# A GAT layer's destination logits: loaded as four rows and spread by two TensorE products, instead of eight broadcast loads

## The chip, the core and the metric

The kernel runs on one core of one Trainium2 chip. The core has TensorE (PE, matrix products into PSUM), VectorE (DVE), ScalarE (ACT), GpSimd (POOL) and SyncE (SP, which here only issues DMAs); 16 DMA engines move data between its memories and HBM. SBUF and PSUM have 128 partitions. The metric is the device time of one execution in microseconds (us).

## The reference

A graph of 12,500 nodes with 32 features and 400,000 edges, sorted by destination. Three graph attention (GAT) layers, a residual and a layer norm, then a message passing step with a two-layer MLP on each edge, a maximum over each node's edges, a residual and a layer norm. One GAT layer:

```python
h = (x @ W.T).reshape(n, heads, ch)
a_s = (h * att_s[None]).sum(-1)
a_d = (h * att_d[None]).sum(-1)
logits = jax.nn.leaky_relu(a_s[src] + a_d[dst], neg_slope)
m = jax.ops.segment_max(logits, dst, num_segments=n)
m = jnp.where(jnp.isfinite(m), m, 0.0)
ex = jnp.exp(logits - m[dst])
denom = jax.ops.segment_sum(ex, dst, num_segments=n)
alpha = ex / (denom[dst] + 1e-16)
out = jax.ops.segment_sum(alpha[:, :, None] * h[src], dst, num_segments=n)
return out.reshape(n, heads * ch) + bias
```

The change is about `a_d[dst]`: for each edge and each of two heads, the destination node's logit.

## The kernel before

**Tiling.** The edge list is cut into four quarters, and each quarter into 196 chunks of 512 edges (the last two have 352 and 320). A chunk tile is 128 partitions x 512: partition 32q + f holds feature f of quarter q's edges, so each half of 16 partitions belongs to one head (heads of 16 channels). A layer is a pass over the 196 chunks, written as a first group of NB = 4 chunks, a hardware loop over groups of four, and a last group; the same pass with other work (the MLP) follows the three layers. Between the passes a node stage turns the sums into the node features and the tables of the next layer.

**Sums per node.** Edges of a node lie side by side, so DVE works with scans along the 512 edges. `r` is a row with +2^126 where an edge continues its node and -2^126 where a new node starts. PE spreads it over the partitions (`restart_row`, into `p_r`, two banks), and ACT copies it to `r_sb`. The node stage writes each node's two destination logits to `aux` in HBM at the node's first edge; everywhere else `aux` holds -2^126. The scan `adf` = max(min(r, last), ad) then carries the logit from the first edge over the node's others (line 1461).

**The load of it, before.** `load_gat` on SP's queue issues, per chunk, eight DMAs (line 427): for each quarter and head the 512 pairs of `aux` are broadcast to 16 partitions of `ad[b]`, with an offset of one element for the second head, so that the wanted value is every second element from 0. With `load_r` that makes 72 per chunk on the semaphore `ld`.

**Features of the source.** POOL gathers them from `table` in HBM, 128 rows per indirect DMA (line 658), into one of four `g` buffers; 13 of the 16 groups of a full chunk come so. The other three ("picks", SEL = 3) are made by PE: one product of 448 columns (line 756) and 14 (line 759) with one-hot weights that ACT computes (lines 972 and 980), and DVE reduces each into `g` (`picked`, line 1442). DVE transposes `g` into `h_sb` (`turn`, line 1452), and PE makes of it the source logits `p_as` (`source`, line 780).

**Order.** The order on each engine is the written one. DVE, per chunk n: `logits(n)` (lines 1470 to 1481), then `lead(n + 1)` (`turn` and the scan adf), the reduces of picks 0 and 1 of chunk n + 2, `sums(n)` (lines 1488 to 1498), and the reduce of pick 2 of chunk n + 2. In the last group the order is `logits(n)`, the reduces of picks 0 and 1 of n + 2, `sums(n)`, `lead(n + 1)`, the reduce of pick 2 of n + 2. PE, per chunk n: `source(n - 1)`, pick 2 of n, `front(n)` (the restart row), picks 0 and 1 of n + 1. Engines wait for each other by counting semaphores (`need(eng, E[name], value)`); a pick waits for its one-hot weights (`oh`) and for DVE to have read the bank it writes (`red`).

Of the kernel before, what the change touches and what calls it, by code (L numbers as in the profile page):

```python
# [18 lines left out]
N_NODES, N_EDGES, F = 12500, 400000, 32  # L19
HID = 64  # L20
P = 128
# [52 lines left out]
def build(nc, I, out):  # L74
# [3 lines left out]
    with ctx:  # L78
# [66 lines left out]
        same_head = [sb(f"same_head{h}", [P, P]) for h in (1, 2)]  # L145
        w_node = [sb(f"w_node{l}", [P, 4, ROW]) for l in range(3)]
# [13 lines left out]
        with nc.sbuf_tensor("nodebuf", [P, 2 * TU * L], fp32) as nodebuf:  # L160
# [98 lines left out]
        p_r, p_as = bank[0:2], bank[3]  # L259
# [76 lines left out]
        def _(eng):  # L336
# [76 lines left out]
            def load_gat(layer, v, b):  # L413
                n = layer * NC + v
                need(eng, E["adf"], n - 1)
                tick(eng, "tickl")
                c = cols(v)
                at, rest = (v, NF) if not isinstance(v, int) or v < NF else (NQ * first(v), 1)
                for q in range(NQ):
                    for h in range(2):  # L420
                        if rest == 1:
                            row = bass.AP(tensor=aux.tensor, offset=(at + q * c) * 2 + h, ap=[[1, 2 * c]])
                        else:
                            rows = bass.AP(tensor=aux.tensor, offset=q * L * 2 + h, ap=[[NQ * L * 2, NF], [1, 2 * L]])
                            row = rows[v, :] if isinstance(v, int) else rows[bass.ds(v, 1), :].rearrange("v k -> (v k)")
                        p0 = q * F + h * F // 2
                        eng.dma_start(ad[b][p0:p0 + F // 2, 0:c, :].rearrange("p e h -> p (e h)"), row.partition_broadcast(F // 2)).then_inc(E[f"ld{b}"], 16)
                load_r(v, b, E[f"ld{b}"])
# [150 lines left out]
        def _(eng):  # L579
            eng.memset(ident[:, :], 0.0).then_inc(S["blk"], 1)  # L580
            for o, pattern, base, mult in ((riota, [[BLK, SAMPLES]], 0, 0), (kid_last[:, :], [[BLK * P, KT]], BLK - 1, BLK),
# [6 lines left out]
            eng.memset(same_head[1][:, :], 1.0)  # L588
            eng.memset(same_head[0][:, :], 0.0).then_inc(S["blk"], 1)
# [7 lines left out]
                              base=0, pattern=[[-1, NQ], [0, F]], channel_multiplier=1).then_inc(S["blk"], 1)  # L597

# [94 lines left out]
        def _(eng):  # L693
# [68 lines left out]
            for layer in range(3):  # L762
# [3 lines left out]
                def front(i, k):  # L766
                    v, b = i * NB + k, k % 2
                    n = v + layer * NC
                    need(eng, E[f"ld{b}"], (v - b) * 72 + (layer * NC * 72 + 144))
                    need(eng, E["mn"], n - 1)  # L770
                    tick(eng, "tickt")
                    restart_row(b, cols(i, k)).then_inc(E["pr"], 1)
# [9 lines left out]
                def first_picks(i, k):  # L782
                    for c in range(2):
# [882 lines left out]
```

## Time and profile before

| | |
|---|---|
| median of three runs | 13,883.89 us (13,883.64 to 13,887.03) |
| the profiled execution | 13,887.03 us; its span 13,885.3 us |
| busy: PE, DVE, ACT, POOL | 10,954.3 us (79%), 11,138.1 (80%), 6,980.5 (50%), 10,370.9 (75%) |
| HBM read, written | 853.16 MB, 351.12 MB |
| granted PE clock over the span | 0.849 |

Busy time of PE is that of products that overlap in its pipeline. Where the layers run, in the slices of the page, PE is busy at 8 tenths or more, DVE at 8, POOL at 7, and the granted clock is at 8; in the MLP pass, the last quarter, the clock is at 9. POOL's busy time does not contain the time in which it issues: the gathers stand one behind the other with 0.3 us between them. In a row of a timeline the columns are start (us), duration (us), engine, line, operation, output<-inputs, shape, count, and in brackets the engine's idle time before it with what ended it. SPq is SP's queue.

### The profile page before, as it was taken

What the parts mean: (1) busy time and instruction counts of PE and PEld (TensorE: products, weight loads), DVE (VectorE), ACT (ScalarE), POOL (GpSimd) and SP (SyncE); (2) the same over time, 40 slices, a digit from 0 to 9 for tenths busy, and PEclk for the clock granted to TensorE, in tenths of its full rate; (3) what the DMA queues carried; (4) which work ended last, traced back from release to release, by engine and by line L of the source; (5) the groups of instructions that cost most, each with busy time, mean ns of one, the idle gap of its engine ahead of it and who ended that gap; (6) DMA issues with size and microseconds to landing.
All of it is one profiled execution on the core that took longest, in us unless ns stands there. A gap on an engine that the chain in (4) does not pass through costs nothing. (4 is left out here: it accounts for less than half of the span.)

```text
span 13885.3 us, 178338 instructions
## 1 busy us (share of the span) xinstructions
PE 10954.3 (79%) x39950; PEld 7721.2 (56%) x39950; DVE 11138.1 (80%) x14344; ACT 6980.5 (50%) x12615; POOL 10370.9 (75%) x10975
## 2 busy tenths in 40 slices
PE   3888888886488888888648888888856999999995
PEld 2655555654356565555435655555534666666663
DVE  6988888887588888888758888888875777777777
ACT  4555555554355555555335555555543444454452
POOL 6777777776777777777677777777767777777777
PEclk6888888887688888888768888888877999999997
DMA  3443334333233333333223333333322333333332
GB/s 99 116 111 110 110 108 111 111 107 85 48 76 77 75 77 76 76 77 76 56 50 75 77 76 76 77 75 77 76 59 82 105 102 103 104 102 105 102 103 68
DMA packets 842585, 1206.26 MB, mean 87 GB/s; under 512 B 303462, under 2 KB 544012, under 8 KB 841868
## 3 DMA queue, kind: packets, MB, share of 16 engines
q1 hardware_dynamic: 377820, 755.18, 18.0%
q0 software_dynamic: 351504, 224.57, 10.4%
q10 hardware_dynamic: 113184, 225.69, 4.4%
q8 instruction: 23, 0.38, 0.0%
q14 instruction: 54, 0.44, 0.0%
HBM read 853.16 MB, written 351.12 MB: 87 GB/s over the span
## 5 line engine op out<-in xcount | busy, mean ns | idle before, releaser
L658 POOL DMA_INDIRECT g<-table,idx x7611 | 7183.0, 944 | 2339.4 <-issue 2319.3
L759 PE MATMUL bank<-tab,oh 128*128 128x448 f32 x24696 | 6379.9, 417 | 0.0
L759 PEld LDWEIGHTS bank<-tab,oh 128*128 128x128 f32 x24696 | 5243.5, 219 | 1003.0 <-issue 557.6
L658 POOL DMA_INDIRECT g<-tablex,idx x2537 | 2394.4, 944 | 773.4 <-issue 773.4
L972 ACT ACTIVATE nodebuf<-nodebuf,key_at 128x384 bf16<-128x384 f32 x5488 | 2862.3, 602 | 31.8 <-DMA nodebuf<-digit 6.7
L780 PE MATMUL bank<-h_sb,w_as 128*128 128x512 f32 x1176 | 897.2, 854 | 1473.2 <-DVE h_sb L1452 1472.7
L759 PE MATMUL bank<-tab,oh_x 128*128 128x448 f32 x8232 | 1832.5, 373 | 0.0
L980 ACT ACTIVATE oh<-nodebuf 128x896 fp32r<-128x896 bf16 x1764 | 1613.4, 946 | 79.6 <-PE bank L759 16.3
L759 PEld LDWEIGHTS bank<-tab,oh_x 128*128 128x128 f32 x8232 | 1503.7, 188 | 224.1 <-issue 117.8
L1004 ACT ACTIVATE xw<-xw 128x512 f32<-128x512 f32 (+1 forms) x588 | 341.3, 580 | 2388.0 <-DVE xw L1481 2388.0
L1452 DVE STREAM_TRANSPOSE h_sb<-g 128x512 f32<-128x512 f32 (+1 forms) x588 | 613.8, 1044 | 830.3 <-DMA g<-table,idx 830.3
L869 ACT ACTIVATE r_sb<-bank 128x512 f32<-128x512 f32 (+2 forms) x784 | 467.1, 596 | 1411.3 <-PE bank L749 1397.4
L780 PEld LDWEIGHTS bank<-h_sb,w_as 128*128 128x128 f32 x1176 | 215.5, 230 | 1692.3 <-DVE h_sb L1452 1303.5
L756 PE MATMUL bank<-mcoef,nodebuf 3*128 3x448 bf16 x2352 | 914.8, 389 | 250.5 <-DVE g L1442 164.4
L1442 DVE TENSOR_REDUCE g<-bank 128x32 f32<-128x448 f32 x1764 | 1004.2, 594 | 108.7 <-PE bank L759 108.7
L1090 ACT ACTIVATE d_b<-bank,b_hid 128x512 f32<-128x512 f32 x196 | 134.4, 686 | 1592.3 <-DVE bank L1565 1592.3
L756 PEld LDWEIGHTS bank<-mcoef,nodebuf 3*128 3x128 bf16 x2352 | 219.9, 93 | 1232.7 <-issue 998.9
L1560 DVE STREAM_TRANSPOSE pc<-g 128x416 f32<-128x416 f32 x196 | 175.3, 894 | 758.1 <-DMA g<-tablex,idx 743.9
L1461 DVE TENSOR_TENSOR_SCAN adf<-bank,adf,ad 128x512 f32<-128x512 f32 (+1 forms) x588 | 712.1, 1211 | 85.5 <-ACT r_sb L869 85.5
L1477 DVE TENSOR_TENSOR_SCAN mb<-r_sb,mb,xw 128x512 f32<-128x512 f32 (+1 forms) x588 | 751.2, 1278 | 20.7
L1492 DVE TENSOR_TENSOR_SCAN s_b<-pc,s_b,xw 128x512 f32<-128x512 f32 (+1 forms) x588 | 750.4, 1276 | 20.8
L1488 DVE TENSOR_TENSOR_SCAN d_b<-pc,d_b,xw 128x512 f32<-128x512 f32 (+1 forms) x588 | 736.6, 1253 | 5.5 <-ACT pc L1005 5.2
(258 smaller groups left out, 11794.2 us busy)
## 6 DMA issues: line engine op xcount, KB each, us to landing
ad<-aux SPq DMA_DIRECT2D x4656, 64.0 KB
state<-o_sb ACTq DMA_DIRECT2D x582, 288.0 KB, 2.1
nodebuf<-keys SPq DMA_DIRECT2D x784, 192.0 KB
g<-table,idx POOLq DMA_INDIRECT x7611
auxx<-wide SPq DMA_DIRECT2D x97, 1056.0 KB
xd_in<-auxx SPq DMA_DIRECT2D x194, 512.0 KB
xe_t<-in_edge_attr SPq DMA_DIRECT2D x196, 256.0 KB
vmax<-o_sb ACTq DMA_DIRECT2D x194, 256.0 KB
```

Of the source, the lines that this page charges most:

```text
L658: eng.indirect_dma_start(o, None, t[:, :], bass.IndirectOffsetOnAxis(ap=idx[k][:, j:j + 1], axis=0)).then_inc(e_g[k][j // (W // 2)], 16)
L756: eng.matmul(o, ms[b_][:, at], mcoef[:, :], start=True, stop=False)
L759: last = eng.matmul(o, hot[:, b, at], tab[:, a, b, :], start=False, stop=(b == NN - 1 and a == 1))
L780: eng.matmul(p_as[:, 0:c], w_as[layer][:, :], h_sb[b][:, 0:c], start=True, stop=True).then_inc(E["pas"], 1)
L972: last = eng.activation(far[:, b, :], kb[b_], ACT.Square, scale=-1.0, bias=key_at[:, b:b + 1])
L980: eng.activation(hot[:, :, at], far[:, :, at], ACT.Relu, scale=-2.0, bias=1.0).then_inc(E["oh"], 1)
L1442: v_.tensor_reduce(view(g[k], c * F, [[1, F]]), view(p_sel[(k + c) % 2], 0, [[TN, F], [1, TN]]), AX.X, ALU.max)\
L1452: v_.transpose(view(h_sb[b], 0, [[1, w], [w, SQ]]), view(g[k], 0, [[F, w], [1, F]])).then_inc(E["tin"], 1)
L1461: v_.tensor_tensor_scan(adf[b][:, 0:c], p_r[b][:, 0:c], view(ad[b], 0, [[2, c]]), adf[1 - b][:, e - 1:e], ALU.min, ALU.max).then_inc(E["ad ...
L1477: v_.tensor_tensor_scan(mb[b][:, 1:c + 1], r_sb[b][:, 0:c], xw[:, 0, 0:c], mb[b][:, 0:1], ALU.min, ALU.max).then_inc(E["mb"], 1)
L1488: v_.tensor_tensor_scan(d_b[b][:, 0:c], pc[:, 0:c], xw[:, 0, 0:c], d_b[1 - b][:, e - 1:e], ALU.mult, ALU.add).then_inc(E["d"], 1)
L1492: v_.tensor_tensor_scan(s_b[b][:, 0:c], pc[:, 0:c], xw[:, 0, 0:c], s_b[1 - b][:, e - 1:e], ALU.mult, ALU.add).then_inc(E["s"], 1)
```

## The change

`ad` is loaded as it lies: one DMA per chunk puts the pairs of each quarter on one of four partitions (`quarters(aux, v)`), and `ld` counts 32 per two buffers instead of 144. Two PE products (line 774 of the new kernel) spread it: the new constant `ad_sel` [4, 2, 128] has a 1 where the output partition belongs to quarter k and head h, and the products for the two heads add up in `p_ad`, which is bank 2, one buffer, free in the layers. `front(n)` holds them behind the restart row; the first waits for the scan adf of chunk n - 1, which read `p_ad` last. DVE's scan reads `r_sb` and `p_ad` instead of `p_r` and `ad`, and waits for the new semaphore `pad`. SP's load of chunk n + 2 waits for `pad` of chunk n instead of the scan adf. In PE's order `front(n)` moves ahead of `source(n - 1)`, except in the last group, where `source` stays ahead of it but the third pick comes behind both. POOL makes `ad_sel` at the start.

```diff
--- before.py
+++ after.py
@@ -143,6 +143,7 @@
         att_col = [sb(f"att_col{l}", [P, 1]) for l in range(3)]
         w_as = [sb(f"w_as{l}", [P, P]) for l in range(3)]
         same_head = [sb(f"same_head{h}", [P, P]) for h in (1, 2)]
+        ad_sel = sb("ad_sel", [NQ, 2, P])
         w_node = [sb(f"w_node{l}", [P, 4, ROW]) for l in range(3)]
         bias = [sb(f"bias{l}", [P, F]) for l in range(3)]
         bias2 = sb("bias_mlp", [P, F])
@@ -256,7 +257,7 @@
         bank = [ctx.enter_context(nc.psum_tensor(f"bank{k}", [P, 512], fp32)) for k in range(6)]
         xw = ctx.enter_context(nc.psum_tensor("xw", [P, 2, 512], fp32))
 
-        p_r, p_as = bank[0:2], bank[3]
+        p_r, p_ad, p_as = bank[0:2], bank[2], bank[3]
         p_hid, p_v = (bank[2][:, :], xw[:, 1, :]), bank[3]
         p_xd = xw[:, 0, :]
         p_t, p_n = bank[0], bank[1:5]
@@ -272,7 +273,7 @@
         q_row = [sem(f"q_row{k}") for k in range(KT)]
 
         E = {n: sem("e_" + n) for n in (
-            "ld0", "ld1", "pr", "rs", "tin", "adf", "pas", "u", "u2", "lm", "mbc", "mb", "mn", "dif", "exp",
+            "ld0", "ld1", "pr", "rs", "pad", "tin", "adf", "pas", "u", "u2", "lm", "mbc", "mb", "mn", "dif", "exp",
             "d", "ph", "s", "ts", "td", "tm", "dm", "st0", "st1",
             "href", "hi", "lo", "lk0", "lk1", "far", "oh", "sel", "red")}
         e_g = [[sem(f"e_g{k}{h}") for h in range(2)] for k in range(NB)]
@@ -412,19 +413,9 @@
 
             def load_gat(layer, v, b):
                 n = layer * NC + v
-                need(eng, E["adf"], n - 1)
+                need(eng, E["pad"], n - 1)
                 tick(eng, "tickl")
-                c = cols(v)
-                at, rest = (v, NF) if not isinstance(v, int) or v < NF else (NQ * first(v), 1)
-                for q in range(NQ):
-                    for h in range(2):
-                        if rest == 1:
-                            row = bass.AP(tensor=aux.tensor, offset=(at + q * c) * 2 + h, ap=[[1, 2 * c]])
-                        else:
-                            rows = bass.AP(tensor=aux.tensor, offset=q * L * 2 + h, ap=[[NQ * L * 2, NF], [1, 2 * L]])
-                            row = rows[v, :] if isinstance(v, int) else rows[bass.ds(v, 1), :].rearrange("v k -> (v k)")
-                        p0 = q * F + h * F // 2
-                        eng.dma_start(ad[b][p0:p0 + F // 2, 0:c, :].rearrange("p e h -> p (e h)"), row.partition_broadcast(F // 2)).then_inc(E[f"ld{b}"], 16)
+                eng.dma_start(ad[b][0:NQ, 0:cols(v), :].rearrange("q e h -> q (e h)"), quarters(aux, v)).then_inc(E[f"ld{b}"], 16)
                 load_r(v, b, E[f"ld{b}"])
 
             def load_sel(layer, x, b):
@@ -586,6 +577,7 @@
             last.then_inc(S["const"], 1)
             eng.memset(qsel[:, :], 0.0).then_inc(S["blk"], 1)
             eng.memset(same_head[1][:, :], 1.0)
+            eng.memset(ad_sel[:, :, :], 0.0)
             eng.memset(same_head[0][:, :], 0.0).then_inc(S["blk"], 1)
             eng.memset(wide[:, :], -BIG).then_inc(S["const"], 1)
             eng.wait_ge(S["blk"], 3)
@@ -595,6 +587,12 @@
             eng.affine_select(out=qsel[:, :].rearrange("p (q f) -> p q f", q=NQ),
                               in_=qsel[:, :].rearrange("p (q f) -> p q f", q=NQ), compare_op=ALU.not_equal, fill=1.0,
                               base=0, pattern=[[-1, NQ], [0, F]], channel_multiplier=1).then_inc(S["blk"], 1)
+
+            for h in range(2):
+
+                o = ad_sel[:, h, :].rearrange("k (q a i) -> k q a i", q=NQ, a=2)
+                eng.affine_select(out=o, in_=o, compare_op=ALU.not_equal, fill=1.0, base=-2 * h,
+                                  pattern=[[-4, NQ], [2, 2], [0, 16]], channel_multiplier=4)
 
             o = same_head[1][:, :].rearrange("p (a i) -> p a i", i=16)
             eng.affine_select(out=o, in_=o, compare_op=ALU.is_ge, fill=0.0, base=0,
@@ -766,10 +764,15 @@
                 def front(i, k):
                     v, b = i * NB + k, k % 2
                     n = v + layer * NC
-                    need(eng, E[f"ld{b}"], (v - b) * 72 + (layer * NC * 72 + 144))
+                    need(eng, E[f"ld{b}"], (v - b) * 16 + (layer * NC * 16 + 32))
                     need(eng, E["mn"], n - 1)
                     tick(eng, "tickt")
-                    restart_row(b, cols(i, k)).then_inc(E["pr"], 1)
+                    c = cols(i, k)
+                    restart_row(b, c).then_inc(E["pr"], 1)
+                    need(eng, E["adf"], n)
+                    for h in range(2):
+                        last = eng.matmul(p_ad[:, 0:c], ad_sel[:, h, :], view(ad[b], h, [[2, c]], parts=NQ), start=(h == 0), stop=(h == 1))
+                    last.then_inc(E["pad"], 1)
 
                 def source(i, k):
                     v, b = i * NB + k, k % 2
@@ -779,36 +782,36 @@
                     c = cols(i, k)
                     eng.matmul(p_as[:, 0:c], w_as[layer][:, :], h_sb[b][:, 0:c], start=True, stop=True).then_inc(E["pas"], 1)
 
-                def first_picks(i, k):
-                    for c in range(2):
-                        pick(layer, i * NB + k, k % 2, c)
+                def picks(i, k):
+                    pick(layer, i * NB + k, k % 2, 2)
+                    if type(i) is not int or i * NB + k + 1 < NC:
+                        for c in range(2):
+                            pick(layer, i * NB + k + 1, (k + 1) % 2, c)
 
                 eng.wait_ge(E["lo"], (layer + 1) * NN)
-                first_picks(0, 0)
-                pick(layer, 0, 0, 2)
-                first_picks(0, 1)
+                pick(layer, 0, 0, 0)
+                pick(layer, 0, 0, 1)
+                picks(0, 0)
                 front(0, 0)
-                for k in range(1, NB):
+                front(0, 1)
+                source(0, 0)
+                picks(0, 1)
+                for k in range(2, NB):
+                    front(0, k)
                     source(0, k - 1)
-                    pick(layer, k, k % 2, 2)
-                    front(0, k)
-                    first_picks(0 if k + 1 < NB else 1, (k + 1) % NB)
+                    picks(0, k)
                 with eng.Fori(1, NI - 1) as i:
                     for k in range(NB):
+                        front(i, k)
                         source(i - (k == 0), (k - 1) % NB)
-                        pick(layer, i * NB + k, k % 2, 2)
-                        front(i, k)
-                        first_picks(i if k + 1 < NB else i + 1, (k + 1) % NB)
+                        picks(i, k)
+                front(NI - 1, 0)
                 source(NI - 2, NB - 1)
-                pick(layer, NC - NB, 0, 2)
-                front(NI - 1, 0)
-                first_picks(NI - 1, 1)
+                picks(NI - 1, 0)
                 for k in range(1, NB):
                     source(NI - 1, k - 1)
-                    pick(layer, NC - NB + k, k % 2, 2)
                     front(NI - 1, k)
-                    if k + 1 < NB:
-                        first_picks(NI - 1, k + 1)
+                    picks(NI - 1, k)
                 source(NI - 1, NB - 1)
             node(3)
 
@@ -1457,8 +1460,9 @@
                     if layer or type(i) is not int or i * NB + k > 0:
                         turn(i, k)
                     need(eng, E["rs"], n + 1)
+                    need(eng, E["pad"], n + 1)
                     need(eng, E["adf"], n)
-                    v_.tensor_tensor_scan(adf[b][:, 0:c], p_r[b][:, 0:c], view(ad[b], 0, [[2, c]]), adf[1 - b][:, e - 1:e], ALU.min, ALU.max).then_inc(E["adf"], 1)
+                    v_.tensor_tensor_scan(adf[b][:, 0:c], r_sb[b][:, 0:c], p_ad[:, 0:c], adf[1 - b][:, e - 1:e], ALU.min, ALU.max).then_inc(E["adf"], 1)
 
                 def logits(i, k):
                     b = k % 2
```

PE's queue in the loop before, one chunk: the source product (`h_sb`), the third pick, the restart row (`r_in`), and the next chunk's first two picks.

```order
L780 MATMUL bank<-h_sb,w_as 128x512 [waits e_u,e_tin]
L71 REGISTER_ALU
L756 MATMUL bank<-mcoef,nodebuf 128x448 [waits e_red,e_oh]
L759 MATMUL bank<-tab,oh 128x448 x14
L749 MATMUL bank<-r_in,qsel 128x512 [waits e_ld1,e_mn]
L71 ISA
L71 REGISTER_ALU [waits e_oh]
L756 MATMUL bank<-mcoef,nodebuf 128x448 [waits e_red]
L759 MATMUL bank<-tab,oh 128x448 x14
L71 REGISTER_ALU
L756 MATMUL bank<-mcoef,nodebuf 128x448 [waits e_red,e_oh]
L759 MATMUL bank<-tab,oh 128x448 x14
```

The same chunk now:

```order
L747 MATMUL bank<-r_in,qsel 128x512 [waits e_ld1,e_mn]
L774 MATMUL bank<-ad,ad_sel 128x512 [waits e_adf]
L774 MATMUL bank<-ad,ad_sel 128x512
L783 MATMUL bank<-h_sb,w_as 128x512 [waits e_u,e_tin]
L71 REGISTER_ALU
L754 MATMUL bank<-mcoef,nodebuf 128x448 [waits e_red,e_oh]
L757 MATMUL bank<-tab,oh 128x448 x14
L71 ISA
L71 REGISTER_ALU [waits e_oh]
L754 MATMUL bank<-mcoef,nodebuf 128x448 [waits e_red]
L757 MATMUL bank<-tab,oh 128x448 x14
```

The restart row and the two new products stand at the head, the wait for the scan (`e_adf`) between them; the source product and the third pick follow.

PE's queue in the last group before, from the source product of chunk 193 to that of chunk 194:

```order
L780 MATMUL bank<-h_sb,w_as 128x512 [waits e_u,e_tin]
L756 MATMUL bank<-mcoef,nodebuf 128x448 [waits e_red,e_oh]
L759 MATMUL bank<-tab,oh 128x448 x14
L749 MATMUL bank<-r_in,qsel 128x352 [waits e_ld0,e_mn]
L756 MATMUL bank<-mcoef,nodebuf 128x448 [waits e_red,e_oh]
L759 MATMUL bank<-tab,oh 128x448 x14
L756 MATMUL bank<-mcoef,nodebuf 128x448 [waits e_red,e_oh]
L759 MATMUL bank<-tab,oh 128x448 x14
L780 MATMUL bank<-h_sb,w_as 128x352 [waits e_u,e_tin]
```

and now:

```order
L783 MATMUL bank<-h_sb,w_as 128x512 [waits e_u,e_tin]
L747 MATMUL bank<-r_in,qsel 128x352 [waits e_ld0,e_mn]
L774 MATMUL bank<-ad,ad_sel 128x352 [waits e_adf]
L774 MATMUL bank<-ad,ad_sel 128x352
L754 MATMUL bank<-mcoef,nodebuf 128x448 [waits e_red,e_oh]
L757 MATMUL bank<-tab,oh 128x448 x14
L754 MATMUL bank<-mcoef,nodebuf 128x448 [waits e_red,e_oh]
L757 MATMUL bank<-tab,oh 128x448 x14
L754 MATMUL bank<-mcoef,nodebuf 128x448 [waits e_red,e_oh]
L757 MATMUL bank<-tab,oh 128x448 x14
L783 MATMUL bank<-h_sb,w_as 128x352 [waits e_u,e_tin]
```

The source product keeps its place; the restart row and the new products come between it and the third pick.

## Rows read from the trace of the kernel before

**Rows 1.** Waits of POOL: us in total, times, longest

```profile
POOL g L658 <- issue: 3092.8, 10146, 0.3
POOL nodebuf L619 <- DMA state<-o_sb: 80.7, 2, 40.5
POOL g L658 <- ACT idx L869: 17.9, 1, 17.9
```

**Rows 2.** The gathers' line, then windows of it: POOL busy, PEclk, DMA share, GB/s

```profile
L658 POOL DMA_INDIRECT g<-table,idx x7611: 940/944/1037, 37.8 to 10278.8; - x196
...
400.00:3300.00 2900.00, 2191.90 (x2323) 0.86 0.40 111
3800.00:6700.00 2900.00, 2191.96 (x2324) 0.84 0.31 76
```

**Rows 3.** DVE in one chunk of layer 0; waits of line 1452, 1900 to 3300

```profile
2017.51 1.21 DVE L1461 TENSOR_TENSOR_SCAN adf<-bank,adf,ad 128x512 f32<-128x512 f32 x1
2025.75 0.58 DVE L1442 TENSOR_REDUCE g<-bank 128x32 f32<-128x448 f32 x1
...
  DMA g<-table,idx: 105.3, 87
```

**Rows 4.** The end of layer 0, timeline of all engines

```profile
3342.66 3.11 PE L759 MATMUL bank<-tab,oh 128*128 128x448 f32 x14
...
3346.13 1.14 DVE L1442 TENSOR_REDUCE g<-bank 128x32 f32<-128x448 f32 x2
...
3354.47 2.07 PE L780 MATMUL bank<-h_sb,w_as 128*128 128x512 f32 x2 [8.70 <-DVE h_sb L1452]
...
3356.95 3.89 PE L759 MATMUL bank<-tab,oh 128*128 128x448 f32 x14
...
3360.88 0.62 DVE L1442 TENSOR_REDUCE g<-bank 128x32 f32<-128x448 f32 x1 [5.39 <-PE bank L759]
...
3381.10 0.62 DVE L1442 TENSOR_REDUCE g<-bank 128x32 f32<-128x448 f32 x1 [5.39 <-PE bank L759]
```

**Rows 5.** The start of layer 0, timeline of all engines

```profile
250.00 3.59 SPq L427 DMA_DIRECT2D ad<-aux  x8
...
256.69 0.58 PE L749 MATMUL bank<-r_in,qsel 4*128 4x512 bf16 x1 [84.90 <-DMA r_in<-rrow]
...
264.20 0.62 DVE L1442 TENSOR_REDUCE g<-bank 128x32 f32<-128x448 f32 x1 [4.99 <-PE bank L759]
```

**Rows 6.** DMA issues of the page: count, KB each

```profile
ad<-aux SPq DMA_DIRECT2D x4656, 64.0 KB
```

**Rows 7.** Pairs of fp32 products in the MLP pass, at either clock

```profile
12004.42 3.68 PE L834 MATMUL bank<-d_b,w_out 128*128 128x512 f32 x4 [1.79 <-ACT d_b L1090]
...
12020.76 1.98 PE L834 MATMUL bank<-d_b,w_out 128*128 128x512 f32 x4
```

**Rows 8.** PE in two chunks of layer 0, timeline

```profile
2017.78 2.07 PE L780 MATMUL bank<-h_sb,w_as 128*128 128x512 f32 x2 [2.86 <-DVE h_sb L1452]
...
2019.78 0.55 PE L756 MATMUL bank<-mcoef,nodebuf 3*128 3x448 bf16 x1
...
2020.26 4.80 PE L759 MATMUL bank<-tab,oh 128*128 128x448 f32 x14
...
2025.50 3.11 PE L759 MATMUL bank<-tab,oh 128*128 128x448 f32 x14
...
2033.72 1.12 PE L780 MATMUL bank<-h_sb,w_as 128*128 128x512 f32 x2 [1.79 <-DVE h_sb L1452]
```

**Rows 9.** Windows: busy of PE, PEld, DVE, ACT, POOL, then PEclk, DMA share, GB/s

```profile
400.00:3300.00 2900.00, 2406.39 (x8656) 1715.06 (x8655) 2566.91 (x3066) 1602.03 (x2886) 2191.90 (x2323) 0.86 0.40 111
...
10900.00:13600.00 2700.00, 2471.91 (x9637) 1698.79 (x9638) 1970.22 (x2664) 1337.88 (x2333) 2040.72 (x2163) 0.97 0.36 103
```

**Rows 10.** Scans of DVE, groups by line: busy us, mean ns, idle before

```profile
L1477 DVE TENSOR_TENSOR_SCAN mb<-r_sb,mb,xw 128x512 f32<-128x512 f32 (+1 forms) x588 | 751.2, 1278 | 20.7
...
L1461 DVE TENSOR_TENSOR_SCAN adf<-bank,adf,ad 128x512 f32<-128x512 f32 (+1 forms) x588 | 712.1, 1211 | 85.5 <-ACT r_sb L869 85.5
```

## The prediction

> **What bounds the kernel now.** I read the waits first, by engine. GpSimd (POOL) issues the edge gathers one behind the other: 10,146 times it waited for nothing but its own issue, 0.3 us each, and once, 17.9 us, for an index tile [rows 1]. One gather takes 944 ns [rows 2], so with 0.305 us of issue (3092.8/10146) a gather costs 1.249 us. A chunk of a GAT layer has 13 of them: 16.24 us. Three layers of 196 chunks go at that pace, and the reader is to see in the windows that the gathers take the same time whether the DMA engines are 40% or 31% busy: 2191.90 us for 2323, 2191.96 us for 2324 [rows 2].
>
> VectorE (DVE) follows. Its transpose of a chunk's gathered features waits for the last gather, 105.3 us over 87 chunks, 1.21 us each [rows 3]. So DVE, with everything it waits for on the way, has a loop of 16.24 - 1.21 = 15.0 us, and 1.21 us is what the change may cost there before it costs anything. As there are four g buffers, a late chunk is made good by the next ones; it is the mean that counts.
>
> TensorE (PE) is in DVE's loop at one point. In one chunk the scan of adf ends at 2017.51 + 1.21 = 2018.72, and the reduce that needs the third pick starts at 2025.75 with no wait [rows 3]. PE has 7.0 us from the scan for whatever stands ahead of the end of that pick.
>
> There are two stretches that gathers do not bound. At the end of a layer the gathers of the last chunks are done, POOL waits 40 us for the last state store (80.7 us in two waits) [rows 1], and DVE in turn waits 5.39 us for a pick, twice [rows 4]. At the start of layer 0 POOL, four chunks ahead, waits 17.9 us for an index [rows 1] that comes behind DVE's first chunks. There every microsecond of the chain goes into the time.
>
> **The change part by part.** Loads: for each chunk eight broadcasts of 16 partitions are replaced by one load of 4. That takes 3.59 us of issue from SP's queue [rows 5] and 8 x 64 - 16 = 496 KB of traffic [rows 6]. In the loop the loads run a chunk ahead and nothing waits for them, so I count nothing. The new wait, for the pad product of two chunks earlier in place of the scan, comes earlier in the chunk; queued behind it on SP are the loads of r_in, keys and digit, of which only digit keeps its place, since it waits for a third pick. ScalarE wants it a chunk later.
>
> PE: two fp32 products of 512 columns per chunk, from 4 partitions. The trace has such a pair in the MLP pass: 1.98 us at the 2.4 GHz level, 3.68 us at 1.2 GHz [rows 7]. That those contract over 128 partitions and these over 4 I take as no difference, since the columns are the same; bounds for this are in rival 2. The new place matters more. The pair waits for the scan of the chunk before, and behind it in PE's queue stand the source product and the third pick. From the end of the scan: pair 1.98, source 1.12, pick 0.3 + 3.11 [rows 7, 8] (0.3 for its first product, which at the low clock starts 0.48 ahead of the rest), and 0.4 for gaps: 6.9 us. DVE wants the pick after 7.0, so at the full clock there is no wait. The r_in product stands ahead of the wait and goes into PE's idle time. At the low clock the stretch is 3.68 + 2.07 + (0.48 + 4.80) + 0.4 = 11.4 us [rows 7, 8], and DVE would wait 4.4 us, more than its 1.21.
>
> So the clock decides. Now the granted clock is 0.86 in layer 0, which with levels of 0.5 and 1 is 28% of the time at the low one; in the MLP pass it is 0.97, or 6% [rows 9]. PE is busy 2406.39 of 2900 us in the first and 2471.91 of 2700 in the second, so idle for 2.8 and 1.4 us in 16.24 [rows 9]. The pair brings 13.5 busy us per chunk to 15.4, less what a faster clock gives back, so the idle time goes to 0.8 to 1.6 us. That is near the MLP pass, and I take its clock, or a little less. With 10% at the low clock a chunk has 1.6 us of it and loses 0.8 us, and all of that in this one stretch is still under 1.21. Term: 0; bounds 0 and, with the present clock, the first rival's.
>
> The Trainium skill ("TensorE: Matmul & The Clock Gate", section "HAM oscillation — how this bites in real kernels") says that a gap in PE's work drops the clock, so that each burst after a gap starts slow. The rows of this loop show the slow start in only some chunks: the source product takes 2.07 us in one and 1.12 us in the next [rows 8]. Read strictly, with every chunk slow, the rule would give 4.4 - 1.2 = 3.2 us on 588 chunks, 15,765 us; by the rows the term is 0. It is the far end of the first rival.
>
> DVE: the scan reads r_sb and the product in PSUM, instead of r in PSUM and every other element of ad. The scan of mb, with those places, takes 1278 ns against 1211 [rows 10]: +0.07 us per chunk, off the 1.21. Bounds 0 and 0.07.
>
> The pair reads every other fp32 element of ad as its moving operand, which no row shows. The Trainium skill ("SBUF — State Buffer", section "Door 1: The DMA port swizzle", on cachelines) has strides of up to four fp32 free; by it the pair stays at 1.98.
>
> End of a layer, three times. PE's queue there has, ahead of the pick that DVE waits for, the source product; now r_in and the pair come in between.
> - First, picks of chunk 194: the second is done at 3342.66 + 3.11 = 3345.8, and DVE wants it at 3346.13 + 0.5 = 3346.6 [rows 4]. The pair adds nearly its 1.98, of which some 0.3 goes into time in which PE waited for DVE's reduce: 1.6, less the 0.8 to spare. +0.8 (bounds 0, 3.0).
> - Second, the third pick of chunk 194: source at 3354.47 takes 2.07, so PE is at its low clock; the pick's 14 products take 3.89 instead of 3.11, slow at first and full at the end [rows 4, 8]. If the rise comes when it comes now, the work put in (r_in, and a pair of 352 columns, 1.98 x 352/512 = 1.4 us at the full clock) runs in the slow time and the pick after it at full speed: it adds its full-speed length, 1.4 and the 0.4 for r_in and a gap, +1.8 (bounds 1.2, 3.3).
> - Third, the same for chunk 195 with 320 columns: +1.5 (bounds 1.0, 2.8).
> - Three scans at +0.07: +0.2.
> Sum 4.3 us per layer, 12.9 for three (bounds 6 and 28).
>
> Start of layer 0, once. The first product now waits for loads until 256.69, of which the issue of eight broadcasts takes 3.6 us [rows 5]; that comes back. Against it stand, ahead of the pick that DVE waits for until 264.20 [rows 5], two r_in products and two pairs, one at each clock: 3.68 + 1.98 less the 3.3 us that the loads come earlier is 2.4; about 1 of it runs in time in which PE waited. +1.5 (bounds -2, +4). Layers 1 and 2 start with empty buffers and the gathers ahead of everything: 0. POOL's three set-up instructions are counted at 0, with at most 1 us in the range.
>
> Sum: 12.9 + 1.5 = +14.4 us. The profiled execution is at 13,887.0, its span 13,885.3, the highest of the three runs, 3.1 above their median of 13,883.9; the additions do not hang on that, so I put them on the median: 13,898 us. About 0.2% (28 us) is what a measurement of this kernel can tell from no change.
>
> **The rivals.**
> 1. PE's clock stays as it is and the slow time falls into the stretch behind the scan, so the end of the third pick becomes the bound in place of the gathers. For it: PE's gap stays where it is, right ahead of this stretch. Against: the higher busy share and the MLP pass's clock. It decides from 1.21/4.4 = 27% of the chunks; at one in three it gives (1.45 - 1.21) x 588 = +141 us: 14,040, slower.
> 2. The pair is slower than its like because of the stride. At twice 1.98 the wait is 1.9 - 1.2 = 0.7 us on 588 chunks: +410, 14,308. Nothing in the rows speaks for it.
> 3. The ends of the layers take it up, for PE's clock rises earlier or r_in's copy helps ScalarE: 13,884 to 13,890.
> 4. With 4,656 broadcasts of 64 KB gone [rows 6] the gathers get faster. 5 ns on each of 7,611 would be -38 us, 13,846, less any cost at the ends. Against it: the two windows at 40% and 31% [rows 2].
>
> **How the numbers follow.** The forecast 0.62, rival 1 0.13, rival 2 0.04, rival 3 0.15, rival 4 0.06. Slower by over 0.2%: rivals 1 and 2 and a little of the forecast, 0.18; faster 0.05; the same 0.77. The forecast's own bounds are 13,884 + (6 - 2) = 13,888 to 13,884 + 33 = 13,917. The range takes in rival 3, some of rival 4 and the beginning of rival 1, down to half of its price: 13,876 to 13,950.
>
> **What the profile after would show.** Right: POOL's gathers at 944 ns with 0.3 us of issue and no new releaser; DVE's wait for the gathers still there, 1.0 to 1.2 us per chunk; a granted clock of 0.93 or more in the layers; the third pick's reduce without a wait of any size; the two waits of 5.39 us grown to about 7; POOL's wait for the state store at 44 us instead of 40. Wrong: waits of POOL for an index in the middle of a layer, DVE's reduce waiting for PE by hundreds of microseconds in sum, a pair that takes over 2.5 us at the full clock, or a span under 13,870.

## The result, and the profile after

The changed kernel takes 14,365.2 us, median of 4 runs (14,356.0 to 14,373.3), against 13,883.8 for the kernel before on the same chip: a ratio of 1.0347, 95% interval 1.0328 to 1.0364. It is slower by 481 us. The forecast was no change, 13,898 us, in a range that ended at 13,950; the time lies far outside. The mechanism is the first rival's, which had been given 0.13, about one chance in eight, and a price of +141 us. In experiments 1 to 3 below the profiled execution is the slowest one, 16 to 23 us above the median, with gathers of 947 ns in place of 944, so times are compared by medians and profiles are read for waits and clocks.

The waits come first, as before: us in total, times, longest. The changed kernel:

```profile
POOL g L656 <- issue: 3060.1, 9886, 1.3
...
DVE g L1445 <- PE bank L757: 1216.8, 579, 11.2
...
PE bank L774 <- DVE adf L1465: 638.3, 576, 8.2
...
POOL g L656 <- ACT idx L872: 408.4, 261, 22.3
...
POOL nodebuf L617 <- issue: 199.4, 389, 81.1
...
DVE h_sb L1455 <- DMA g<-table,idx: 171.5, 2, 86.1
POOL nodebuf L617 <- DMA state<-o_sb: 163.2, 2, 82.2
```

And three waits of the kernel before over its whole span:

```profile
DVE h_sb L1452 <- DMA g<-table,idx: 830.3, 547, 86.9
...
POOL nodebuf L619 <- issue: 158.7, 389, 40.4
DVE g L1442 <- PE bank L759: 108.7, 27, 9.7
```

Read together they say where the time went. DVE's reduce of the third pick waits for PE in nearly every chunk now: 1216.8 us where it was 108.7, so 1108 more. Of that, 659 us went into time in which DVE had waited for gathers: its transpose's wait fell from 830.3 to 171.5, and the two waits left, of up to 86.1 us, are not in the loop. That was the whole slack. The other 449 us held DVE up. Once DVE is all four `g` buffers behind, POOL waits for the next index tile, which ScalarE writes only when DVE has transposed the buffer: 408.4 us in 261 waits, against 17.9 once [rows 1]. And each layer ends with DVE's backlog still to be worked off: POOL's wait for the last state store is 82 us where it was 40. Two of these three waits stand under the store (163.2 us in sum, against 80.7), the third is the longest of the row that is put down to "issue", 81.1 where it was 40.4. The sum for POOL: 408.4 - 17.9 = +390.5 for indices, 163.2 - 80.7 = +82.5 and 199.4 - 158.7 = +40.7 for the ends, and -32.7 of issue (3060.1 against 3092.8). That makes +481; the span grew by 14,363.4 - 13,885.3 = 478.1.

The windows (PE, PEld, DVE, ACT, POOL busy, then the clock, DMA share, GB/s) answer to [rows 2] and [rows 9]:

```profile
400.00:3300.00 2900.00, 2714.88 (x8927) 1745.16 (x8926) 2450.38 (x2917) 1517.79 (x2742) 2102.53 (x2229) 0.84 0.28 75
3800.00:6700.00 2900.00, 2666.23 (x8704) 1710.97 (x8705) 2390.27 (x2841) 1481.37 (x2675) 2127.01 (x2254) 0.83 0.19 42
```

2229 gathers in layer 0's stretch where there were 2323. In layer 0 PE is busy 94% of the time, 83% before, and its clock is 0.84, not the 0.93 or more that the forecast needed. The busy share rose and the clock fell, from 0.86. (A lower clock also makes the same products longer, so part of the higher share is its effect.) One chunk in the timeline shows what that does (start, duration, engine, and in brackets the idle time before it):

```profile
2018.12 0.38 PE L747 MATMUL bank<-r_in,qsel 4*128 4x512 bf16 x1
2018.30 1.20 DVE L1465 TENSOR_TENSOR_SCAN adf<-r_sb,adf,bank 128x512 f32<-128x512 f32 x1
...
2019.56 2.81 PE L774 MATMUL bank<-ad,ad_sel 4*128 4x512 f32 x4 [1.05 <-DVE adf L1465]
2022.29 2.08 PE L783 MATMUL bank<-h_sb,w_as 128*128 128x512 f32 x2
2024.30 0.55 PE L754 MATMUL bank<-mcoef,nodebuf 3*128 3x448 bf16 x1
2024.78 4.34 PE L757 MATMUL bank<-tab,oh 128*128 128x448 f32 x14
...
2029.16 0.62 DVE L1445 TENSOR_REDUCE g<-bank 128x32 f32<-128x448 f32 x1 [2.55 <-PE bank L757]
```

From the end of the scan (2019.50) to the end of the pick (2029.12) are 9.6 us. The pair's 2.81 us lie between its like's 1.98 and 3.68 [rows 7], the source product is at the low clock (2.08 against 1.12 [rows 8]), and so is most of the pick (4.34, between 3.11 and 4.80 [rows 8]). DVE loses 2.55 us here; over 588 chunks the extra wait is 1108/588 = 1.88 us, and the slack was 1.21.

### The profile page after: what moved, and what is told of

The parts are those of the page before. It is cut to its first block and busy times, and to the rows that moved or that the text cites. A ratio compares the mean times of both kernels' runs of the same rounds, so it can differ in the third digit from the quotient of the medians.

```text
span 14363.4 us, 171130 instructions
## 1 busy us (share of the span) xinstructions
PE 12377.8 (86%) x42302; PEld 8090.6 (56%) x42302; DVE 11172.0 (78%) x14344; ACT 6967.5 (49%) x12615; POOL 10368.5 (72%) x10978
## 5 line engine op out<-in xcount | busy, mean ns | idle before, releaser
L757 PE MATMUL bank<-tab,oh 128*128 128x448 f32 x24696 | 6213.7, 409 | 0.0
L757 PEld LDWEIGHTS bank<-tab,oh 128*128 128x128 f32 x24696 | 5118.4, 214 | 859.2 <-issue 426.6
L975 ACT ACTIVATE nodebuf<-nodebuf,key_at 128x384 bf16<-128x384 f32 x5488 | 2862.0, 601 | 31.6 <-DMA nodebuf<-digit 6.5
L774 PE MATMUL bank<-ad,ad_sel 4*128 4x512 f32 (+1 forms) x2352 | 1511.8, 770 | 638.3 <-DVE adf L1465 638.3
L1445 DVE TENSOR_REDUCE g<-bank 128x32 f32<-128x448 f32 x1764 | 1027.8, 608 | 1216.8 <-PE bank L757 1216.8
L1015 ACT ACTIVATE u_sb<-xw 128x512 f32<-128x512 f32 (+1 forms) x588 | 350.8, 597 | 2223.2 <-DVE xw L1474 2223.2
L774 PEld LDWEIGHTS bank<-ad,ad_sel 4*128 4x128 f32 x2352 | 425.2, 199 | 1160.4 <-DVE adf L1465 812.1
L783 PE MATMUL bank<-h_sb,w_as 128*128 128x512 f32 x1176 | 1003.7, 949 | 82.5 <-DVE h_sb L1455 82.5
L1465 DVE TENSOR_TENSOR_SCAN adf<-r_sb,adf,bank 128x512 f32<-128x512 f32 (+1 forms) x588 | 710.7, 1209 | 80.5 <-PE bank L774 80.5
L1455 DVE STREAM_TRANSPOSE h_sb<-g 128x512 f32<-128x512 f32 (+1 forms) x588 | 612.5, 1042 | 171.5 <-DMA g<-table,idx 171.5
```

The costliest lines, as they stand in the source:

```text
L757: last = eng.matmul(o, hot[:, b, at], tab[:, a, b, :], start=False, stop=(b == NN - 1 and a == 1))
L774: last = eng.matmul(p_ad[:, 0:c], ad_sel[:, h, :], view(ad[b], h, [[2, c]], parts=NQ), start=(h == 0), stop=(h == 1))
L783: eng.matmul(p_as[:, 0:c], w_as[layer][:, :], h_sb[b][:, 0:c], start=True, stop=True).then_inc(E["pas"], 1)
L975: last = eng.activation(far[:, b, :], kb[b_], ACT.Square, scale=-1.0, bias=key_at[:, b:b + 1])
L1445: v_.tensor_reduce(view(g[k], c * F, [[1, F]]), view(p_sel[(k + c) % 2], 0, [[TN, F], [1, TN]]), AX.X, ALU.max)\
L1455: v_.transpose(view(h_sb[b], 0, [[1, w], [w, SQ]]), view(g[k], 0, [[F, w], [1, F]])).then_inc(E["tin"], 1)
```

## The experiments

Each was timed against the kernel before on its own chip. The intervals of most ratios reach 0.1% to either side, some 13 us, so differences below that are told as measured and not as shown, unless the waits of the trace say the same. The diffs show the lines that matter; the first and last groups of each layer follow the loop except where it is said.

**1. Place or amount? The old order with the new products.** PE's order is that of before, with the pair directly behind `restart_row`, so behind the third pick; data path and products are the changed kernel's.

```diff
-                        front(i, k)
                         source(i - (k == 0), (k - 1) % NB)
-                        picks(i, k)
+                        pick(layer, i * NB + k, k % 2, 2)
+                        front(i, k)
+                        first_picks(i if k + 1 < NB else i + 1, (k + 1) % NB)
```

> The changed kernel with TensorE's order of before: source product, third pick, then restart row and pair, then the next chunk's first two picks; the loads of four rows, the pair and the scan's new inputs stay. Theory A (the place: the pair stands between the scan and the third pick, and VectorE waits 2.1 us per chunk for that pick): that wait goes, the gathers bound the layers again, 13,870 to 13,910 us. Theory B (the amount: TensorE, busy 94% of the layer, has no room for 2 to 3 us more wherever they stand): little changes, 14,200 to 14,370 us, and VectorE's wait moves to the first two picks.

13,893.5 us, ratio 1.0006 (0.9997 to 1.0016). The waits of DVE:

```profile
DVE h_sb L1455 <- DMA g<-table,idx: 831.9, 545, 86.7
...
DVE g L1445 <- PE bank L757: 138.6, 73, 9.7
```

DVE waits for the gathers as before, and hardly more for picks. The same PE work costs 9 us in this place, which cannot be told from nothing, and 481 in the other. The clock is 0.89, 0.88 and 0.88 in the three layers, higher than in either kernel, so the place also changes the clock.

**2. The new order without the products.** The kernel before, loads and scan as they were, with PE's order of the changed kernel.

```diff
+                        front(i, k)
                         source(i - (k == 0), (k - 1) % NB)
-                        pick(layer, i * NB + k, k % 2, 2)
-                        front(i, k)
-                        first_picks(i if k + 1 < NB else i + 1, (k + 1) % NB)
+                        picks(i, k)
```

> The kernel before, eight broadcast loads and no pair, with the new order of TensorE alone (restart row, source, third pick, first two picks). Theory A: without the pair the third pick is as early as before, 13,875 to 13,900 us. Theory C (the order itself costs, by another grouping of idle time and a lower clock): 14,000 us or more.

13,895.1 us, ratio 1.0008 (0.9999 to 1.0018), and a clock of 0.84, 0.83 and 0.83 in the layers. The low clock with the new order measures 11 us, inside its interval, while no pair stands ahead of the source product and the pick. The 481 us need the pair.

**3. The same pair over 128 partitions.** The pair's length and result are the same; 124 of the rows have zero weights, and `ad` is cleared beyond the key numbers at the start.

```diff
-        ad_sel = sb("ad_sel", [NQ, 2, P])
+        ad_sel = sb("ad_sel", [P, 2, P])
-... view(ad[b], h, [[2, c]], parts=NQ) ...
+... view(ad[b], h, [[2, c]]) ...
```

> The changed kernel with the pair contracted over 128 partitions instead of 4 (zero weights on the other 124, result the same). Same columns, so same length at either clock. Theory D (products over 4 rows leave the clock as low as idle time does): the granted clock in the layers goes from 0.84 to 0.93 or more, the source product is at its 1.1 us in most chunks, and the time falls to 13,890 to 14,050 us. Theory E (the gap of 1.05 us ahead of the pair, on top of a long stretch of work, keeps it low): clock and time stay, 14,330 to 14,400 us.

13,907.1 us, ratio 1.0016 (1.0006 to 1.0026): 458 of the 481 us are gone. The window of layer 1, then DVE's waits:

```profile
3800.00:6700.00 2900.00, 2548.32 (x9269) 1672.70 (x9270) 2554.50 (x3034) 1584.58 (x2860) 2192.91 (x2320) 0.93 0.21 45
...
DVE g L1447 <- PE bank L759: 473.4, 318, 9.4
DVE h_sb L1457 <- DMA g<-table,idx: 461.4, 352, 86.4
```

PE is busy 88% (92% in this window of the changed kernel) at a clock of 0.93. The picks still come late in half of the chunks (318 of 588), but 473.4 - 108.7 = 365 us more is inside the slack, and the other wait fell by the same: 830.3 - 461.4 = 369. The source product's two parts, shortest, median and longest in ns over the stretch 3800 to 6700, show the clock right behind the pair, in the changed kernel and in this one:

```profile
L783 PE MATMUL bank<-h_sb,w_as x336: 592/1061/1222, 3860.9 to 6696.1; 128*128 128x512 f32 x168
```

```profile
L785 PE MATMUL bank<-h_sb,w_as x358: 590/592/1061, 3802.7 to 6698.0; 128*128 128x512 f32 x179
```

Behind a pair over 4 partitions the median part runs at the low level, behind one over 128 at the full one. The means of that stretch, from the timelines of both runs (some 160 chunks each), in us:

| pair over | pair | source product | the third pick's 14 products | start of the pair to end of the pick |
|---|---|---|---|---|
| 4 | 2.6 | 1.7 | 4.4 | 8.9 |
| 128 | 2.8 | 1.3 | 3.1 | 7.3 |

The pair itself is no faster over 128. What is gained is the clock behind it: the pick runs at full speed, 3.1 us, in place of 4.4. Two chunks of (3), one behind a longer gap and one behind a short one:

```profile
5084.30 3.78 PE L776 MATMUL bank<-ad,ad_sel 128*128 128x512 f32 x4 [2.89 <-DVE adf L1467]
5087.88 1.91 PE L785 MATMUL bank<-h_sb,w_as 128*128 128x512 f32 x2
...
5090.09 3.10 PE L759 MATMUL bank<-tab,oh 128*128 128x448 f32 x14
...
5101.22 2.07 PE L776 MATMUL bank<-ad,ad_sel 128*128 128x512 f32 x4 [1.05 <-DVE adf L1467]
5103.12 1.02 PE L785 MATMUL bank<-h_sb,w_as 128*128 128x512 f32 x2
...
5104.36 3.10 PE L759 MATMUL bank<-tab,oh 128*128 128x448 f32 x14
```

In both the pick is at full speed.

**4. Half of the pair.** Only head 0's product, over 4 partitions; the second head's logits are left out of the result.

```diff
-                    for h in range(2):
-                        last = eng.matmul(p_ad[:, 0:c], ad_sel[:, h, :], view(ad[b], h, [[2, c]], parts=NQ), start=(h == 0), stop=(h == 1))
+                    last = eng.matmul(p_ad[:, 0:c], ad_sel[:, 0, :], view(ad[b], 0, [[2, c]], parts=NQ), start=True, stop=True)
```

> The changed kernel with one product instead of the pair; the second head's logits are left out, so its output is not the reference's. TensorE has 1 to 1.8 us less ahead of the third pick. Theory A: VectorE's wait falls from 2.1 us to about 0.6 per chunk on the mean, below the 1.2 that the gathers leave, so 13,880 to 13,950 us: the cost is not in proportion to the work. Theory B: in proportion, about half of the 480 us, 14,080 to 14,180 us.

13,902.8 us, ratio 1.0014 (1.0004 to 1.0023). Not half of the loss but 4% of it. Layer 1, then DVE's waits:

```profile
3800.00:6700.00 2900.00, 2560.75 (x8945) 1710.16 (x8946) 2565.80 (x3038) 1582.05 (x2857) 2192.04 (x2324) 0.88 0.21 45
...
DVE g L1444 <- PE bank L757: 462.2, 235, 9.6
...
DVE h_sb L1454 <- DMA g<-table,idx: 429.4, 316, 86.7
```

The reduce waits 353 us more than before, which the slack takes. The clock is 0.88 with one such product, 0.83 with two, and 0.83 with none (2). So it is not simply that more work over 4 partitions means a lower clock. The run does show that the loss is not in proportion to the work: a shorter stretch at a somewhat higher clock stays under the slack.

**5. Both cures together.** The old order (1) and 128 partitions (3).

> The changed data path with PE's order of before (as in e1) and the pair of products contracted over 128 partitions, 124 of them with zero weights (as in e3). Theory D (products that contract over 4 partitions leave TensorE's clock low): the granted clock in the three windows of the layers rises from e1's 0.87 to 0.89 to 0.93 or more. Theory A (the place of the pair decides the time): the gathers stay the bound, time 13,885 to 13,900 us, DVE's transpose waits for them 800 us or more in sum. Rival (e3's clock came from its being late, with PE's idle time elsewhere): the clock stays at 0.87 to 0.89, same time.

13,892.6 us, ratio 1.0004 (0.9995 to 1.0014). Layer 1:

```profile
3800.00:6700.00 2900.00, 2582.67 (x9297) 1722.34 (x9297) 2541.11 (x3038) 1599.03 (x2863) 2192.09 (x2324) 0.93 0.19 45
```

The expected rise came, from 0.88 in (1) to 0.93, with the gathers as the bound in both (DVE's transpose waits 843.4 us for them here). So the clock of the 128 partitions is not an effect of a kernel that is less late. With it the clocks of layer 1 fill a table:

| PE's order | no pair | pair over 4 | pair over 128 |
|---|---|---|---|
| old | 0.84 | 0.88 | 0.93 |
| new | 0.83 | 0.83 | 0.93 |

In either order the pair over 128 has the higher clock. The rest does not reduce to the partitions: in the old order the pair over 4 raised the clock, from 0.84 to 0.88, and in the new one it did not.

**6 and 7. In between: 32 and 64 partitions**, in the new order, with the edit of (3).

> The changed kernel with the pair contracted over 32 partitions, 28 of them with zero weights. The length of a product is the same. 4 partitions gave a granted clock of 0.84 and 14,365 us, 128 gave 0.94 and 13,907. Theory D in proportion to the partitions: clock 0.86 to 0.87, 14,200 to 14,330 us. Theory D as a step below 32: as 128 partitions, 13,900 to 13,930. As a step above 32: as 4, 14,340 to 14,380.

> The same with 64 partitions, 60 of them with zero weights. In proportion: clock 0.88 to 0.90, 14,000 to 14,200 us. As a step below 64: 13,900 to 13,930. As a step above 64: 14,340 to 14,380.

13,973.9 us with 32 (ratio 1.0063, 1.0047 to 1.0080) and 13,940.3 with 64 (1.0037, 1.0022 to 1.0051), at clocks of 0.89 and 0.91. Neither a step nor a straight line, so none of the ranges expected for the two runs held: most of the gain comes between 4 and 32. Waits with 32:

```profile
DVE g L1447 <- PE bank L759: 819.7, 384, 11.2
...
DVE h_sb L1457 <- DMA g<-table,idx: 187.2, 29, 86.0
POOL nodebuf L619 <- DMA state<-o_sb: 143.9, 2, 78.4
...
POOL g L658 <- ACT idx L874: 49.5, 75, 21.9
```

The extra wait is 819.7 - 108.7 = 711 us, the transpose's wait has given up 643 of the 659 that it had. What is left shows up at POOL, as indices (+31.6) and at the layers' ends (+63.2 in the two under the store).

**8. Is it any product over 4 partitions?** The kernel before, with the short bf16 product of `r_in` over 128 partitions.

```diff
-                return eng.matmul(p_r[b][:, 0:c], qsel[0:NQ, :], r_in[b][:, 0:c], start=True, stop=True)
+                return eng.matmul(p_r[b][:, 0:c], qsel[:, :], r_in[b][:, 0:c], start=True, stop=True)
```

> The kernel before with one thing changed: the short bf16 product of r_in is contracted over 128 partitions in place of 4, 124 of them with zero weights. Nothing of the change is in it. Theory D: the granted clock in layer 0 rises above 0.86 (0.87 to 0.92, since this product is only one of some 47 in a chunk), the time stays 13,880 to 13,890 us since the gathers are the bound, and DVE's wait for the gathers grows from 1.2 us a chunk. Rival (only the long fp32 pair matters, or the clock follows busy time alone): 0.86 as before, same time.

13,887.7 us against 13,887.7, ratio 1.0001 (0.9991 to 1.0010), and a clock of 0.85 in all three layers, where it was 0.86, 0.84 and 0.85. The expected rise did not come, and the transpose's wait stayed at 828.9. Layer 1:

```profile
3800.00:6700.00 2900.00, 2402.46 (x8581) 1717.77 (x8581) 2546.08 (x3039) 1587.22 (x2858) 2192.19 (x2323) 0.85 0.29 76
```

This product takes 0.38 us of 16; the low clock of the kernel before is not its doing.

**9. The price of the layer ends.** As (5), but with the changed kernel's order in the last group of each layer.

> As e5 (pair over 128 partitions, PE's order of before) everywhere but in the last group of each layer, where PE's order is the changed kernel's: the pair ahead of the third pick. It measures the forecast's term for the ends of the layers. By the prediction's sum: POOL's wait for the last state store about 4 us longer than e5's 44.3 in each layer, in all 9 to 13 us above e5, 13,902 to 13,906. Rival (prediction's rival 3, the ends cost nothing): within 3 us of e5.

13,904.1 us, ratio 1.0012 (1.0003 to 1.0021): 17.3 above the kernel before on its chip, where (5) was 4.9 above it on its own, so 12.4 for the order of the ends, at the edge of what two chips can be compared by. POOL's wait for the store, and the two waits of DVE for a third pick at the end of layer 0, in (9):

```profile
POOL nodebuf L619 <- DMA state<-o_sb: 97.9, 2, 49.7
```

```profile
3356.57 2.71 PE L776 MATMUL bank<-ad,ad_sel 128*128 128x352 f32 x4
...
3359.69 4.71 PE L759 MATMUL bank<-tab,oh 128*128 128x448 f32 x14
...
3364.43 0.62 DVE L1447 TENSOR_REDUCE g<-bank 128x32 f32<-128x448 f32 x1 [9.26 <-PE bank L759]
...
3388.13 0.62 DVE L1447 TENSOR_REDUCE g<-bank 128x32 f32<-128x448 f32 x1 [9.02 <-PE bank L759]
```

In (5) the two waits for the store come to 86.8, in the kernel before to 80.7 [rows 1], and each wait of DVE was 5.39 [rows 4].

**10. The pair behind all picks.** As (5), with the pair behind the first two picks of the next chunk.

```diff
                         front(i, k)
                         first_picks(i if k + 1 < NB else i + 1, (k + 1) % NB)
+                        pair(i, k)
```

> As e5, but with the pair behind the first two picks of the next chunk, so that in PE's queue no pick stands behind it until the next chunk's source product. Theory A (what stands ahead of a pick decides): the gathers stay the bound in the layers, and at the ends the first picks of the last chunks come 2 us earlier than in e5, POOL's wait for the state store 40 to 42 us in place of 44.3, time 13,883 to 13,890. Rival (the scan of adf then waits for the pair and holds DVE): DVE waits for the pair by over 300 us in sum and the time is 13,900 or more.

13,887.4 us, ratio 1.0000 (0.9991 to 1.0009), 0.6 above the kernel before and 16.7 below (9) on the same chip, with no overlap between the executions of the two (13,884.2 to 13,889.1, and 13,898.6 to 13,909.4). The waits of POOL and DVE:

```profile
POOL nodebuf L619 <- DMA state<-o_sb: 82.1, 2, 41.1
...
DVE h_sb L1467 <- DMA g<-table,idx: 787.2, 546, 86.5
...
DVE adf L1477 <- PE bank L781: 98.0, 60, 81.6
```

POOL's longest wait for the store is back at 41.1 us, where (5) has 44.3; the 4.9 us of (5) are too few to be told from nothing by the times alone. The scan does not wait for the pair to any extent: 98.0 us, of which 81.6 are one wait. This version has the whole data path of the change, with 496 KB per chunk less to load, and costs nothing that can be seen. It gains nothing either, since the gathers are the bound.

## Why the prediction was wrong

**What bounds the kernel: right.** The gathers, with a slack behind them: 1.21 us forecast, 659/588 = 1.12 measured over the span. Where DVE's extra wait stays well under 659 us in sum (365 in (3), 353 in (4)) the new order costs 23 and 18 us. With 671 in (7) and 711 in (6), at the edge, it costs 53 and 86, and with 1108 in the changed kernel 481.

**The stretch behind the scan: right.** Pair, source product, third pick. The timeline shows it, (1) shows that the pair must stand ahead of the pick to cost anything that can be seen, and (3) that it must also leave the clock low.

**The step that failed** is this one: "That those contract over 128 partitions and these over 4 I take as no difference, since the columns are the same." For a product's length it held: in layer 1 the shortest and longest parts of the pair are 604 and 1217 ns over 4 partitions, 610 and 1223 over 128. For the clock it did not. The forecast took the clock from the MLP pass, 0.97, whose products contract over 128 partitions, and put "10% at the low clock" on the chunk; from that came "Term: 0" for the pair in the loop. With 128 partitions the clock is 0.93, and the time is 13,907, inside the range. With 4 it stayed at 0.84, the slow time fell behind the scan, and DVE's added wait was 1.88 us per chunk in place of the 0.8 that were allowed for. The term that was put at 0 measured 458 us, the difference between the changed kernel and (3), with the backlog at the layers' ends in it. The text promised bounds for this difference in rival 2, but that rival priced only the stride; the difference in rows was never given a price of its own. No row of the kernel before showed a long product over few partitions, so the clock of the layers, 0.86 [rows 9], had to count as a bound as good as the MLP pass's.

The Trainium skill ("TensorE: Matmul & The Clock Gate", section "What's actually happening") says that the clock follows how busy the PE has been. In the window of layer 1 PE is 92% busy at 0.83 with 4 partitions and 88% busy at 0.93 with 128, and (1) is 92% busy at 0.88. The low clock lengthens products and so raises the share, but the products in PE's queue are the same in the changed kernel and in (3). Busy time as the profile counts it does not account for these clocks; the measurement decides. The Trainium skill ("TensorE: Matmul & The Clock Gate", section "HAM oscillation — how this bites in real kernels") describes a kernel in which every burst of products starts slow behind a long wait for a DMA. Layer 1 of (3) agrees in part. Every pair there has a gap of 1.04 us or more ahead of it. Of the 93 pairs behind a gap of 1.6 us or more 83 took over 2.4 us, that is, were slow at least in part; of the 85 behind a shorter one 7 did. In the changed kernel the gaps are short, 1.1 us on the mean, and still 102 of 165 pairs behind gaps under 1.6 us were slow, so gaps do not explain its clock.

**Rival 1: right in mechanism, too small.** It named the wait, its place and its releaser. It put a wait of 4.4 us on a slow chunk and one slow chunk in three, 1.45 us on the mean; the mean wait added was 1.88. By its own sum that gives (1.88 - 1.21) x 588 = 394 us. Its price also missed the layers' ends, where a DVE that is behind has to catch up before the last store: 3 x 41 = 123 us in the changed kernel, some of which is the ends' own cost, below. That it was given 0.13 rests on the failed step.

**Layer ends: right in place, too small.** 12.9 forecast, with bounds of 6 and 28. (9) against (10), in which the pair stands behind the picks, measures 16.7, and (9) is 17.3 above the kernel before, where the forecast in all was +14.4. The two waits of DVE were to grow from 5.39 to about 7 us and POOL's for the store from 40 to 44; in (9) they are 9.26, 9.02 and up to 49.7. What failed is the sentence "If the rise comes when it comes now": it did not. The pair of 352 columns ran slow, 2.71 us in place of 1.4, and the pick behind it took 4.71 where it had been 3.89 [rows 4], not the 3.11 of full speed that the sum relied on. The new order alone, without the pair, measured 11 us in (2), inside its interval; whether that is a cost, and why, the runs do not settle.

**Start of layer 0: not measured by itself.** In (10), whose order there is the old one, nothing can be seen; +1.5 was the forecast.

**The scan with its new places: wrong by its 0.07 us.** 1209 ns against 1211 [rows 10]:

```profile
L1465 DVE TENSOR_TENSOR_SCAN adf<-r_sb,adf,bank 128x512 f32<-128x512 f32 (+1 forms) x588 | 710.7, 1209 | 80.5 <-PE bank L774 80.5
```

**Rival 2, the stride: fell.** 2.07 us for the pair at the full clock in (3), against 1.98. **Rival 4, fewer DMAs and faster gathers: fell.** The DMA engines' share went from 0.31 to 0.19 in layer 1 and a gather takes 944 ns in both:

```profile
L656 POOL DMA_INDIRECT g<-table,idx x7611 | 7182.3, 944 | 2698.3 <-issue 2286.8 <-ACT idx L872 408.4 <-DMA table<-th 3.2
```

Still open is why 4 partitions leave the clock low. The runs show that the clock is higher the more partitions this pair contracts over, zero weights or not, in either order. They also show that the order and the number of products matter (0.88 with the pair over 4 in the old order, 0.88 with one product in the new one, 0.83 with none or two). They do not show what the chip measures.

## What to carry to other kernels

Put a new product behind the work that another engine waits for, not ahead of it: the same two products cost 481 us ahead of the third pick and 9 behind it. Before taking a clock from another stage, ask whether its products are of the same kind, in partitions as well as in columns; a long product over few partitions can be given zero rows at no cost in its own length. And where an engine has slack, price both sides of it: in this loop a wait under the slack cost next to nothing, and over it its whole excess, with the backlog once more at the end of every layer.

## What the runs showed of the hardware

Two fp32 products of 512 columns per chunk in the changed kernel's order gave a granted clock in layer 1 of 0.83 over 4 partitions, 0.89 over 32, 0.91 over 64 and 0.93 over 128, and times of 14,365, 13,974, 13,940 and 13,907 us, with PE busy 92, 92, 91 and 88% of that layer. In the old order the clock was 0.88 over 4 and 0.93 over 128, with no difference in time to be seen. In (3) the pair was slow at least in part in 83 of 93 chunks behind a gap of 1.6 us or more and in 7 of 85 behind a shorter one. A short bf16 product over 4 partitions, 0.38 us in 16, had no such effect.
